# Rank sums moved to another PSUM bank, slot block placed ahead of the attention sum, last scatters taken earlier

## The chip, the cores and the metric

The kernel runs on one core of a Trainium2 chip. The metric is the device time of one execution in microseconds (us); lower is better. The engines are named as in the profile: PE (TensorE), PEld (its weight loads), DVE (VectorE), ACT (ScalarE), POOL (GpSimd), SP (SyncE).

## The reference

The program is one layer of a vision transformer on 64 images of 2x104x104, all in float32:

```python
h = tok(x, gamma, beta, W, b)            # 4 shifted copies + x, image norm, 8x8 patch convolution -> (64, 169, 128)
h = h + attn(layernorm(h), Wqkv, Wout, bout, proj)
h = h + ffn(layernorm(h), Wg, W, V, W2)

# attn: 8 heads of 64, q' = exp(q proj^T), k' = exp(k proj^T)
D_inv = 1.0 / (einsum('bhnf,bhf->bhn', q_prime, k_prime.sum(axis=2)) + 1e-06)
out = einsum('bhnf,bhfd->bhnd', q_prime, einsum('bhmf,bhmd->bhfd', k_prime, v)) * D_inv[..., None]

# ffn: 8 experts, the best 2 of each token, softmax of their two gate values as weights
topv, topi = top_k(x @ Wg, 2); w = softmax(topv)
y = sum_e gw[..., e] * (silu(x @ W[e]) * (x @ V[e])) @ W2[e]
```

## The kernel before

The work has two stages. The token stage goes through the 32 pairs of images in 35 steps (function `step(n, k, g, ...)`, written once for each engine), as a pipeline: in step n the conv and the first layer norm are done for pair n (flag `a`), keys, queries and the context of pair n-1 (`b`), the attention output, its sum and the gate values of pair n-2 (`c`, `mc`), and the sorting by expert of pair n-3 (`d`, `md`). Here k is n modulo 4. Steps 4 to 27 are six turns of a loop of four steps each; steps 0 to 3 and 28 to 34 are written out. Steps 32, 33 and 34 have no conv, and lack one more of the other parts each. The next images' patches are turned in pieces (`front(0)` to `front(3)`) in the steps with k = 1, 2 and 3. The step with k = 0 has instead ACT's sums over the next images (`image_sums`, two large activations).

The expert stage then runs 92 tiles of 256 rows through their experts. It reads the rows from a DRAM table `sorted_rows`, into which the token stage has written (scattered) each token twice, once for each of its experts.

Each engine takes its instructions strictly in the order of the program; semaphores join them. Nothing plans that order: it is the order of the code. The parts that the change touches are:

- `rank()` on PE (L545): two small matmuls into `ranks` (in PSUM bank 5 before) that count for each token how many tokens ahead of it have the same expert. It stands behind the output matmuls (L645) of the same step, which fill bank 7. In steps 33 and 34 it stands earlier, between filler matmuls (`idle_products`), in step 32 ahead of the context matmuls.
- `place()` on DVE (L995 to L1017), here called the slot block: nine small instructions. Three make the token's weights from `egap` (an ACT exponential, L1177), the other six read `ranks` and make the row numbers `sloti`. The last that needs the counts (L1010) counts `rank_read`.
- The attention sum on DVE (L946): two instructions that add bank 7 to `h1T` and count `attn_added`. PE's matmuls into `h2_rows` (L663, bank 2) wait for it; ACT copies `h2_rows` out (L1205), and DVE's second layer norm and gate choice (L800 to L970) read them. Bank 2 is also used by the three transposes L605, read by the first layer norm (`ln1_x`).
- `scatter()` on POOL (L1238): for each pair six indirect DMAs. POOL also makes the row copies (L1262 to L1266) and the two inverse roots of the layer norms (`root`, L1221 and L1223).
- At the end of the token stage PE issues 39 filler matmuls (L713) and then waits for the first tile's rows. SP loads these (L1327) when the table is made and when all scatters have landed:

```python
            sp.wait_ge(s("pads_out"), 16 * (1 + E))
            for q in range(2):
                sp.wait_ge(s(f"scattered{q}"), NPAIR // 2 * 96)
            expert_sync(sp, "rows", first)
```

## Time and profile before

| | |
|---|---|
| median of 3 runs | 1161.29 us (1161.08 to 1161.64) |
| profiled execution | 1161.64 us, its span 1159.8 us |
| busy in the span: PE | 1101.4 us (95%) |
| DVE | 880.8 us (76%) |
| POOL | 629.8 us (54%) |
| ACT | 562.0 us (48%) |
| granted PE clock | 0.991 of full speed |

All times in the rows are in us from the span's start unless marked ns. A row of the timeline is: start, duration, engine, line, operation, output<-inputs, and in brackets how long the engine stood idle before it and what released it. A few of an engine's like instructions in a row are merged (x2). `bank` stands for any PSUM bank, `attn` for the pieces of one SBUF tensor (q and k features, `h2` and others). The token stage lasts to about 694 us, the expert stage from there to the end.

### The profile page before, as it was taken

What the parts mean: (1) busy time and instruction counts of PE and PEld (TensorE: products, weight loads), DVE (VectorE), ACT (ScalarE), POOL (GpSimd) and SP (SyncE); (2) the same over time, 40 slices, a digit from 0 to 9 for tenths busy, and PEclk for the clock granted to TensorE, in tenths of its full rate; (3) what the DMA queues carried; (4) which work ended last, traced back from release to release, by engine and by line L of the source; (5) the groups of instructions that cost most, each with busy time, mean ns of one, the idle gap of its engine ahead of it and who ended that gap; (6) DMA issues with size and microseconds to landing.
All of it is one profiled execution on the core that took longest, in us unless ns stands there. A gap on an engine that the chain in (4) does not pass through costs nothing.

```text
span 1159.8 us, 30223 instructions
## 1 busy us (share of the span) xinstructions
PE 1101.4 (95%) x8672; PEld 935.7 (81%) x8673; DVE 880.8 (76%) x3310; ACT 562.0 (48%) x1307; POOL 629.8 (54%) x656
## 2 busy tenths in 40 slices
PE   3899999999999999999999789999999999999995
PEld 3667777777777777777777579999999999999995
DVE  5468887887888888878877657777777777777774
ACT  3444535436354354363344215555555555555552
POOL 0103445445445454444454463877777777777675
PEclk9899999999999999999999999999999999999998
DMA  8270131311301213101010332444434434344443
GB/s 167 44 200 21 34 76 32 78 30 32 80 30 43 67 34 76 32 30 34 28 34 30 109 88 42 55 55 55 55 50 56 54 53 55 53 57 55 54 56 30
DMA packets 76009, 65.58 MB, mean 57 GB/s; under 512 B 12338, under 2 KB 66802, under 8 KB 75926
## 3 DMA queue, kind: packets, MB, share of 16 engines
q0 software_dynamic: 32704, 24.99, 15.4%
q1 hardware_dynamic: 41990, 38.71, 13.9%
q10 hardware_dynamic: 1232, 0.85, 0.3%
q8 instruction: 42, 0.69, 0.3%
q14 instruction: 41, 0.34, 0.1%
HBM read 32.81 MB, written 31.71 MB: 56 GB/s over the span
## 4 chain that ended last, share of the span: by engine, by line
PE 81%; DVE 9%; issue 3%; DMA 3%; POOL 1%; ACT 1%; SPq 1%; POOLq 0%; DVEq 0%; ACTq 0%
PE bank L1353 21%; PE bank L1365 13%; PE bank L645 7%; PE bank L583 5%; PE bank L694 5%; PE bank L707 4%; PE bank L681 4%; PE bank L683 3%; PE bank L682 3%; PE bank L700 3%; DVE patches L794 2%; PE bank L447 2%; PE bank L576 2%; DMA out_rows<-yo,dest 2%; PE bank L1341 2%
## 5 line engine op out<-in xcount | busy, mean ns | idle before, releaser
L1480 POOL DMA_INDIRECT out_rows<-yo,dest x184 | 327.5, 1780 | 134.9 <-issue 91.0
L1353 PE MATMUL bank<-xT_e,wv 128*128 128x256 f32 x2208 | 288.2, 286 | 0.9 <-DVE xT_e L1430 0.9
L1353 PEld LDWEIGHTS bank<-xT_e,wv 128*128 128x128 f32 x2208 | 271.3, 189 | 1.2 <-DVE xT_e L1430 1.2
L1241 POOL DMA_INDIRECT sorted_rows<-xrow_all,sloti x192 | 191.9, 999 | 83.7 <-issue 54.1
L1404 ACT ACTIVATE sil<-bank 128x256 f32<-128x256 f32 x368 | 141.5, 385 | 162.0 <-PE bank L1353 141.8
L1365 PE MATMUL bank<-w,hid 128*128 x1472 | 179.8, 275 | 2.8 <-DVE hid L1437 2.8
L1365 PEld LDWEIGHTS bank<-w,hid 128*128 128x128 f32 x1472 | 171.5, 192 | 3.5 <-issue 3.3
L1437 DVE TENSOR_TENSOR hid<-sil,bank 128x256 f32<-128x256 f32 x368 | 145.0, 418 | 25.7 <-ACT sil L1404 23.2
L1419 DVE TENSOR_TENSOR wv<-wv_all,wv 128x1024 fp32r<-128x1024 f32 x92 | 112.8, 1226 | 68.0 <-issue 41.4
L1156 ACT ACTIVATE attn<-bank 128x256 f32<-128x256 f32 x128 | 49.5, 386 | 159.7 <-issue 118.8
L1388 ACT CAST wv<-wv_all 128x1024 fp32r x92 | 96.2, 1046 | 38.9 <-issue 30.0
L1262 POOL COPY xrow_all<-xrow_all 128x384 f32<-128x384 f32 x32 | 16.2, 507 | 159.8 <-issue 149.2
L583 PE MATMUL bank<-patches,wct 128*128 128x338 f32 x320 | 101.5, 465 | 0.0
L794 DVE TENSOR_TENSOR patches<-bank,gam 128x416 f32<-128x416 f32 (+3 forms) x160 | 71.8, 503 | 17.9 <-PE bank L447 17.0
L583 PEld LDWEIGHTS bank<-patches,wct 128*128 128x128 f32 x320 | 59.6, 194 | 28.9 <-issue 1.6
L645 PE MATMUL bank<-attn 128*128 128x169 f32 x512 | 81.4, 312 | 0.6 <-DVE attn L851 0.6
L707 PE MATMUL bank<-wvo,attn 128*64 128x136 f32 x1024 | 75.9, 287 | 2.3 <-ACT attn L1196 1.4
L645 PEld LDWEIGHTS bank<-attn 128*128 128x128 f32 x512 | 75.3, 192 | 2.0 <-DVE attn L851 0.8
L1221 POOL TENSOR_SCALAR vare<-mv 128x3 f32<-128x3 f32 x64 | 12.5, 195 | 113.5 <-issue 63.2
L1171 ACT ACTIVATE attn<-bank 128x512 f32<-128x512 f32 x96 | 57.5, 598 | 30.8 <-PE bank L683 29.3
L1151 ACT COPY attn<-bank 128x272 f32<-128x272 f32 x128 | 50.0, 390 | 42.7 <-PE bank L707 39.6
L707 PEld LDWEIGHTS bank<-wvo,attn 128*64 128x64 f32 x1024 | 56.7, 136 | 14.6 <-ACT attn L1151 6.9
(191 smaller groups left out, 1891.5 us busy)
## 6 DMA issues: line engine op xcount, KB each, us to landing
xr<-sorted_rows SPq DMA_DIRECT2D x92, 130.0 KB
raw<-in_x SPq DMA_DIRECT2D x64, 84.5 KB
raw<-in_x SPq DMA_DIRECT2D x60, 78.0 KB
out_rows<-attn SPq DMA_DIRECT2D x64, 58.5 KB
sorted_rows<-xrow_all,sloti POOLq DMA_INDIRECT x192
out_rows<-yo,dest POOLq DMA_INDIRECT x184
wv_all<-in_L_ffn_W SPq DMA_DIRECT2D x8, 256.0 KB, 6.4
wv_all<-in_L_ffn_V SPq DMA_DIRECT2D x8, 256.0 KB, 6.6
```

Of the source, the lines that this page charges most:

```text
L583: t = pe.matmul(bank[1][:, 0:PT], wct[:, q], patches[:, par, q, 2 * k:2 * k + 2].rearrange("p b t -> p (b t)"), start=(q == 0), stop=(q == 4))
L645: t = pe.matmul(bank[7][:, TOK * i:TOK * i + TOK], mm[:, pc, i, j, 0:D], qf[:, pc, j, TOK * i:TOK * i + TOK], start=(j == 0), stop=(j == 3))
L707: t = pe.matmul(o_[64 * (h % 2):64 * (h % 2) + 64, col:col + D + HEADS], gT[:, i, NF * h:NF * h + NF], wvo[:, h], start=True, stop=True)
L794: t = ve.tensor_tensor(dst[:, lo:hi], src[:, i0:i0 + hi - lo, :, dy:dy + NP1], gam[:, q, lo:hi].unsqueeze(2).to_broadcast([128, hi - lo, G ...
L1241: po.indirect_dma_start(sorted_rows, bass.IndirectOffsetOnAxis(sloti[:, p, j, ch:ch + 1], 0), xrow[:, p, j, ch], None).then_inc(s(f"scatte ...
L1353: q = pe.matmul(bank[fc][:, TT * m:TT * m + TT], wv[:, w, w_, m, cols], xT[:, p, x_], start=(w_ + x_ == 0), stop=(w_ == 1))
L1365: q = pe.matmul(bank[4 + p][:, D * a:D * a + D], hid[:, p, fc, 128 * a:128 * a + 128], w2[:, bass.ds(e, 1), fc].rearrange("p e n -> p (e n ...
L1388: ac.copy(wv[:, w, 0].rearrange("p m n -> p (m n)"), wv_all[:, bass.ds(e, 1)].rearrange("p e m n -> p (e m n)")).then_inc(s("w_high"), 1)
L1404: ac.activation(sil[:, fc % 2], bank[fc][:, 0:TT], ACT.Silu).then_inc(s("silu_done"), 1)
L1419: ve.tensor_tensor(wv[:, w, 1].rearrange("p m n -> p (m n)"), wv_all[:, bass.ds(e, 1)].rearrange("p e m n -> p (e m n)"), wv[:, w, 0].rear ...
L1437: ve.tensor_tensor(hid[:, p, fc], sil[:, fc % 2], bank[fc][:, TT:2 * TT], ALU.mult).then_inc(s("h_done"), 1)
L1480: po.indirect_dma_start(out, bass.IndirectOffsetOnAxis(dest[:, p, a:a + 1], 0), yo[:, p, a], None, compute_op=ALU.add).then_inc(s(f"added{ ...
```

## The change

`ranks` moves from bank 5 to bank 2. So `rank()` no longer waits for an exponential that reads bank 5 but for bank 2's last reader, the h2 matmuls wait in addition until `ranks` has been read, and the second query matmul group (`q_feature(1)`, bank 5) loses its wait. On DVE the slot block goes ahead of the attention sum. On POOL the held-over scatters wait for `d8_done` of one step earlier, they are held over only up to step 31, and from step 31 on each step scatters its own pair, with 1, 3, 2 and 1 of the three chunks ahead of the second root in steps 31, 32, 33 and 34.

```diff
-        ranks = bank[5][:, 0:(NCH + 1) * E]
+        ranks = bank[2][:, 0:(NCH + 1) * E]
@@ tensor
                 def rank():
                     pe.wait_ge(s("before_step"), NCH * (md + 1))
-                    if b:
-                        pe.wait_ge(s("k_exp"), NCH * mb + 2)
+                    if a:
+                        pe.wait_ge(s("ln1_x"), n + 1)
+                    else:
+                        pe.wait_ge(s("h2_copied"), n - 2)
+                        pe.wait_ge(s("logit_read"), n - 2)
...
-                    q_feature(0)
-                    at_least(pe, s("rank_read"), n - 3)
-                    q_feature(1)
+                    for j in range(2):
+                        q_feature(j)
...
                     if a:
                         pe.wait_ge(s("ln1_x"), n + 1)
+                    if d:
+                        pe.wait_ge(s("rank_read"), md + 1)
                     for ch in range(NCH):
                         t = pe.matmul(h2_rows[:, ch], ...)
@@ vector
+                if d:
+                    place(md, pd, 96 * half(-3))
                 if c:
                     ve.wait_ge(s("out_done"), mc + 1)
...
                     t.then_inc(s("attn_added"), 1)
-                if d:
-                    place(md, pd, 96 * half(-3))
@@ gpsimd
-                if 3 < n < NPAIR + 2:
-                    wait_alone(po, setup_met, (s("sloti_ready"), md), (s("w1_ready"), md), (s("d8_done"), md + 2))
+                if a and n > 3:
+                    wait_alone(po, setup_met, (s("sloti_ready"), md), (s("w1_ready"), md), (s("d8_done"), md + 1))
                     scatter(range(1), 1 - pd)
                     scatter(range(1, 2), 1 - pd, (0,))
...
-                if 3 < n < NPAIR + 2:
-                    if not a:
-                        po.wait_ge(s(f"scattered{1 - pd}"), 96 * ((md - 1) // 2) + 48)
+                if a and n > 3:
                     scatter(range(1, 2), 1 - pd, (1,))
                     scatter(range(2, NCH), 1 - pd)
-                late = n < NPAIR + 1
+                late = n + 1 < NPAIR
+                before_root = {NPAIR: 3, NPAIR + 1: 2}.get(n, 1)
...
                 if d and not late:
-                    scatter(range(1))
+                    scatter(range(before_root))
...
-                    scatter(range(1, NCH))
+                    scatter(range(before_root, NCH))
```

DVE's instructions in a step of the loop with k = 0, before (h1T is the attention sum, esum to sloti the slot block):

```order
L938 TENSOR_TENSOR xT<-bank,xT 128x384 [waits xT_high]
L946 SCALAR_TENSOR_TENSOR h1T<-bank,bout_sb,h1T 128x256 [waits out_done]
L946 SCALAR_TENSOR_TENSOR h1T<-bank,bout_sb,h1T 128x2x41
L999 TENSOR_SCALAR esum<-egap 128x3 [waits scattered1,egap_ready]
L1001 RECIPROCAL xrow_all<-esum 128x3 [waits esum_ready]
L1003 TENSOR_TENSOR xrow_all<-egap,xrow_all 128x3 [waits w0_ready]
L1007 TENSOR_TENSOR slots<-bank,cst 128x24 [waits rank_done]
L1009 COPY counts<-bank 128x8
L1010 CAST before<-before 128x8
L1012 TENSOR_TENSOR pslot<-slots,pick 128x48 [waits slots_ready]
L1014 TENSOR_REDUCE slotf<-pslot 128x6 [waits pslot_ready]
L1016 TENSOR_TENSOR sloti<-slotf,cst 128x6 [waits slotf_ready]
```

The same place in the changed kernel (its own line numbers):

```order
L942 TENSOR_TENSOR xT<-bank,xT 128x384 [waits xT_high]
L1003 TENSOR_SCALAR esum<-egap 128x3 [waits scattered1,egap_ready]
L1005 RECIPROCAL xrow_all<-esum 128x3 [waits esum_ready]
L1007 TENSOR_TENSOR xrow_all<-egap,xrow_all 128x3 [waits w0_ready]
L1011 TENSOR_TENSOR slots<-bank,cst 128x24 [waits rank_done]
L1013 COPY counts<-bank 128x8
L1014 CAST before<-before 128x8
L1016 TENSOR_TENSOR pslot<-slots,pick 128x48 [waits slots_ready]
L1018 TENSOR_REDUCE slotf<-pslot 128x6 [waits pslot_ready]
L1020 TENSOR_TENSOR sloti<-slotf,cst 128x6 [waits slotf_ready]
L952 SCALAR_TENSOR_TENSOR h1T<-bank,bout_sb,h1T 128x256 [waits out_done]
L952 SCALAR_TENSOR_TENSOR h1T<-bank,bout_sb,h1T 128x2x41
```

The nine instructions have changed places with the two of the attention sum; nothing else moves on DVE, and it is so in every step from 3 on.

POOL's instructions at the end of the token stage, from the last held-over scatters of step 33 to the copy of step 34, before:

```order
L1241 DMA sorted_rows<-xrow_all,sloti 89344x130 [waits scattered1]
L1241 DMA sorted_rows<-xrow_all,sloti 89344x130 x2
L1262 COPY xrow_all<-xrow_all 128x3x128 [waits tok_next,ln2_x,const_in]
L1264 COPY xrow_all<-tokid 128x3 x2
L1266 TENSOR_SCALAR tokid<-tokid 128x3 [waits row_ready,const_in]
L1241 DMA sorted_rows<-xrow_all,sloti 89344x130 [waits w1_ready,sloti_ready,const_in]
L1241 DMA sorted_rows<-xrow_all,sloti 89344x130
L1221 TENSOR_SCALAR vare<-mv 128x3 [waits ln2_x,ln2_mv,const_in]
L1223 TENSOR_TENSOR rstd<-vare,cst 128x3 [waits ln2_vare]
L1241 DMA sorted_rows<-xrow_all,sloti 89344x130 [waits sloti_ready,const_in]
L1241 DMA sorted_rows<-xrow_all,sloti 89344x130 x3
L1262 COPY xrow_all<-xrow_all 128x3x128 [waits tok_next,ln2_x,const_in]
```

The same place in the changed kernel (step 33, up to the copy of step 34):

```order
L1265 COPY xrow_all<-xrow_all 128x3x128 [waits ln2_x,const_in,tok_next,sloti_ready]
L1267 COPY xrow_all<-tokid 128x3 x2
L1269 TENSOR_SCALAR tokid<-tokid 128x3 [waits row_ready,const_in]
L1245 DMA sorted_rows<-xrow_all,sloti 89344x130 [waits w1_ready,sloti_ready,const_in]
L1245 DMA sorted_rows<-xrow_all,sloti 89344x130 x3
L1225 TENSOR_SCALAR vare<-mv 128x3 [waits ln2_x,ln2_mv,const_in]
L1227 TENSOR_TENSOR rstd<-vare,cst 128x3 [waits ln2_vare]
L1245 DMA sorted_rows<-xrow_all,sloti 89344x130 [waits sloti_ready,const_in]
L1245 DMA sorted_rows<-xrow_all,sloti 89344x130
L1265 COPY xrow_all<-xrow_all 128x3x128 [waits ln2_x,const_in,tok_next,sloti_ready]
```

Of pair 30's six scatters four now stand ahead of step 33's root and two behind it, where it was two and four; the six held-over ones ahead of the copy are gone from this step.

## Rows read from the trace of the kernel before

**Rows 1.** Busy time by stretch: stretch, length, busy (instructions) by engine, PEclk, DMA share, GB/s.
```profile
60.00:640.00 580.00, 569.31 (x4390) 422.59 (x4390) 469.11 (x2143) 265.79 (x689) 265.91 (x417) 1.00 0.20 51
640.00:650.00 10.00, 6.49 (x32) 5.04 (x33) 6.28 (x29) 2.46 (x7) 4.63 (x6) 1.00 0.89 244
696.00:697.00 1.00, 1.00 (x7) 1.00 (x7) 1.00 (x1) 0.00 (x0) 0.00 (x0) 0.50 0.26 91
698.00:700.00 2.00, 2.00 (x18) 2.00 (x17) 0.86 (x4) 1.27 (x3) 0.00 (x0) 0.89 0.00 0
696.00:1159.00 463.00, 450.34 (x3862) 449.54 (x3861) 346.57 (x917) 259.54 (x549) 327.53 (x184) 0.99 0.39 52
```

**Rows 2.** Timeline of DVE in step 20 (k = 0), around the attention sum.
```profile
421.67 0.56 DVE L938 TENSOR_TENSOR xT<-bank,xT 128x384 fp32r<-128x384 f32 x1 [0.51 <-issue]
422.29 0.70 DVE L946 SCALAR_TENSOR_TENSOR h1T<-bank,bout_sb,h1T 128x256 f32<-128x256 f32 x2
422.90 0.16 DVE L999 TENSOR_SCALAR esum<-egap 128x3 f32<-128x3 f32 x1
...
424.18 0.22 DVE L740 TENSOR_SCALAR part<-colsum,cst 112x2 f32<-112x2 f32 x1
```

**Rows 3.** Timeline of PE in the same step.
```profile
421.75 0.26 PE L550 MATMUL bank<-both,whole_numbers 128*128 128x24 f32 x1
...
423.96 0.96 PE L663 MATMUL bank<-ident_gate,h1T 128*128 128x136 f32 x6
```

**Rows 4.** Timeline, DVE and PE in steps 6 and 18 (k = 2).
```profile
153.14 0.70 DVE L946 SCALAR_TENSOR_TENSOR h1T<-bank,bout_sb,h1T 128x256 f32<-128x256 f32 x2 [0.75 <-PE bank L645]
...
154.89 0.87 PE L663 MATMUL bank<-ident_gate,h1T 128*128 128x136 f32 x6
...
383.60 0.70 DVE L946 SCALAR_TENSOR_TENSOR h1T<-bank,bout_sb,h1T 128x256 f32<-128x256 f32 x2 [0.81 <-PE bank L645]
...
385.56 0.87 PE L663 MATMUL bank<-ident_gate,h1T 128*128 128x136 f32 x6
```

**Rows 5.** Timeline, DVE and PE in step 28, the first written out behind the loop.
```profile
576.14 0.70 DVE L946 SCALAR_TENSOR_TENSOR h1T<-bank,bout_sb,h1T 128x256 f32<-128x256 f32 x2 [0.31 <-issue]
...
578.17 0.96 PE L663 MATMUL bank<-ident_gate,h1T 128*128 128x136 f32 x6
```

**Rows 6.** Waits of POOL, 60 to 690 us: total, times, longest.
```profile
POOL sorted_rows L1241 <- PE bank L576: 20.5, 16, 1.4
```

**Rows 7.** Timeline of PE at the end of the token stage.
```profile
674.97 17.08 PE L713 MATMUL bank<-cst 128*128 128x256 f32 x78
694.18 0.41 PE L1341 MATMUL bank<-cst,xr 128*128 128x128 f32 x2 [2.13 <-DMA xr<-sorted_rows]
695.51 2.93 PE L1353 MATMUL bank<-xT_e,wv 128*128 128x256 f32 x12 [0.92 <-DVE xT_e L1430]
```

**Rows 8.** Chain that ended last, around the first tile's rows: start, duration, what.
```profile
689.52 2.30 DMA sorted_rows<-xrow_all,sloti
...
692.05 1.99 DMA xr<-sorted_rows
```

**Rows 9.** Timeline of POOL in steps 33 and 34.
```profile
671.51 1.00 POOL L1241 DMA_INDIRECT sorted_rows<-xrow_all,sloti  x1 [3.39 <-DVE sloti L1016]
...
680.34 0.60 POOL L1262 COPY xrow_all<-xrow_all 128x384 f32<-128x384 f32 x1
...
682.81 1.00 POOL L1241 DMA_INDIRECT sorted_rows<-xrow_all,sloti  x1 [0.56 <-issue]
```

**Rows 10.** Timeline of DVE in steps 33 and 34.
```profile
662.70 1.94 DVE L851 TENSOR_TENSOR attn<-attn,bank 128x338 f32<-128x338 f32 x4
...
671.81 0.32 DVE L803 BATCH_NORM_AGGREGATE mv<-bns 128x2 f32<-128x6 f32 x3
...
675.13 0.16 DVE L856 TENSOR_TENSOR gaps<-gap,rstd 128x3 f32<-128x3 f32 x1 [0.46 <-POOL rstd L1223]
...
677.39 0.17 DVE L1016 TENSOR_TENSOR sloti<-slotf,cst 128x6 uint32<-128x6 f32 x1
```

## The prediction

> **What bounds the kernel now.** I read the page's busy shares first: PE is busy for 95% of the span and no other engine for more than 76%. Then busy time by stretch: from 60 to 640 us PE works 569.3 of 580 us, in the expert stage 450.3 of 463 us, both at practically the full clock [rows 1]. So in both stages PE's own work sets the time. What any other engine does earlier there brings nothing, and what makes PE stop is paid in full. In between lies one stretch where PE is not the bound, the end of the token stage. There the chain that ended last runs from POOL's last scatter through its landing (2.30 us) and the load of the first tile's rows (1.99 us) to PE's first transpose at 694.18 [rows 7, 8]. PE has fillers until 674.97 + 17.08 = 692.05 and then stands for 2.13 us [rows 7]. The clock falls to half behind that pause: 0.50 at 696 us, 0.89 from 698 to 700 [rows 1]. The sum has therefore three places: what the new order costs PE in the steady steps, what the scatters give at the end, and what the clock does behind it. I go by the profiled execution (1161.64 us, of which 1.8 us lie outside its span) and take off 0.35 us at the end, since the median is 1161.29.
>
> **Steady steps, the slot block ahead of the attention sum.** In step 20, DVE ends xT's low part at 422.23, starts the sum at 422.29, then the block at 422.90, and the instruction behind the block starts at 424.18 [rows 2]. The block thus takes 424.18 - 422.90 = 1.28 us. PE's h2 matmuls, which need the sum, start at 423.96 [rows 3], while the sum was done at 422.29 + 0.70 = 422.99: a slack of 0.97 us. DVE came late to the sum in this step (no idle time stands before L946), so the whole block now comes in front of it. The sum ends at 422.29 + 1.28 + 0.70 = 424.27, and with 0.05 us to PE the matmuls start at 424.32, which is 0.36 us later than before. Behind h2, PE goes on in order with matmuls that waited for nothing, and what follows (ACT's copy, DVE's second norm) hangs on h2 itself, so I see nothing that gives the 0.36 us back. The loop has six steps with k = 0, hence 6 x 0.36 = **2.2 us lost**.
>
> In the other steps DVE has idle time ahead of the sum (0.81 us in step 18, 0.75 in step 6, 0.31 in step 28 [rows 4, 5]), and the block's first three instructions fit in it. Its other six wait for the rank matmuls, which end 1.95 us ahead of h2 in step 20 (421.75 + 0.26 to 423.96) [rows 3] and stand at the same distance, or further, in the other steps. The six need about 0.9 of the block's 1.28 us, the sum 0.70 and the signal 0.05, together 1.65 us: no stall, with 0.3 us to spare in steps 28 to 31 and more elsewhere. One thing speaks against that. In step 18 the sum starts at 383.60 although DVE had been idle for 0.81 us and PE had already gone over to its next matmuls; I can't tell from the trace what held it. If that hold falls on the block as a whole, the sum ends at 383.60 + 1.28 + 0.70 + 0.05 = 385.63 against h2 at 385.56, and in step 6 at 155.17 against 154.89 [rows 4]. So the six steps with k = 2 cost between 0 and 6 x 0.28 = 1.7 us. I take the row of step 18, 0.07 x 6 = **0.4 us lost**. Steps with k = 1 and 3 come out without a stall either way.
>
> **Edits on PE at nothing.** The query matmuls' wait for `rank_read` goes, but the block is over by 424.18 in step 20 [rows 2], and that group comes only behind h2 and all the context matmuls, so it never held PE; h2's new wait for the same count is met before the sum is done, as the block stands ahead of it on DVE. The rank matmuls wait for `ln1_x`, which the transposes ahead of them in PE's order wait for too. In steps 33 and 34 they wait for ACT's copy and the gate values of the step before, both done before DVE makes the choice on which they wait anyway.
>
> **POOL in the steady steps, at nothing.** Sixteen times POOL waited for `d8_done`, 20.5 us in total, at most 1.4 us at once [rows 6]. That wait goes, the scatters start that much earlier. PE never waits for them, and the first root behind them is waited for by DVE only for its own length.
>
> **The end of the token stage.** In step 33 DVE is done with its normalising at 662.70 + 1.94 = 664.64 [rows 10] and then idle; the rank matmuls of that step are done by then. So pair 30's slots are ready at about 666.0 and not just before 671.51, where POOL now waits for them [rows 9]. POOL can issue four scatters, each (689.52 - 682.81) / 5 = 1.34 us after the other [rows 8, 9], from 666.2 to 671.6, and is free when the second norm's moments are there (671.81 + 0.32 = 672.13 [rows 10]). The root then ends at about 673.4, so DVE's 0.46 us of idle time before L856 goes, and the last slots come at 677.39 + 0.17 - 0.43 = about 677.1. POOL has only two scatters and the copies between the root and these: 673.6 + 2 x 1.34 gives 676.3, the copies took 682.81 - 680.34 = 2.5 us up to the start of the next scatter [rows 9], so the last six start at about 678.8 and not at 682.81. That is 4.0 us earlier. The rows for the first tile would be there at 694.18 - 4.0 = 690.2.
>
> But PE is in its fillers until 692.05, and their start hangs on the choice of pair 31, which nothing here moves. The 4.0 us are worth only what PE stood: 2.13 less 0.05, **2.1 us gained**. What is late next are the fillers, with 1.9 us of margin over the rows; so contention between the scatters and the other DMAs there may cost up to that and shows nowhere. What I cost at nothing here: in step 31 two scatters of pair 28 come ahead of the second root and delay it by about 0.8 us, but DVE needs that root only behind the whole reciprocal chain of step 32.
>
> **The clock behind it.** With no pause at 692, PE has only the wait between transposes and the first expert matmul (0.92 us [rows 7]) left. Before, the expert matmuls ran from 695.51 to 698 at half clock and for 2 us at 0.89: 2.5 x 0.5 + 2 x 0.11 = 1.5 us lost. From 640 to 650 us PE was busy for only 6.49 of 10 us and kept its clock [rows 1]; the new pause is much shorter than that idle time. So I take **1.5 us gained**; the bounds are 0 and 1.5.
>
> **The sum.** -2.1 - 1.5 + 2.2 + 0.4 = -1.0 us; 1161.64 - 1.0 = 1160.6, less 0.35: **1160.3 us** as a median. Its own range, with the k = 2 term from 0 to 1.7 and 0.5 us either way at the end, is 1159.4 to 1162.0.
>
> **Rivals.**
> *The stalls don't reach the end (faster).* The block's time could shrink where it now stands, or later idle time of PE (10.7 us from 60 to 640 [rows 1]) could take up a delay. For it: 0.36 us is little. Against it: no wait of PE there is longer than some tenths, and all hang on PE's own progress. Then only the gains stand: 1161.29 - 3.6 = 1157.7.
> *The clock falls all the same.* The two waits of the first tile could be enough. Then 1160.3 + 1.5 = 1161.8.
> *The block is longer in its new place (slower).* POOL's scatters of 1.00 us [rows 9] lie shortly before; if DVE's block is held by half of one, 0.5 us, each k = 0 step costs 0.86 and each of steps 28 to 31 about 0.2 us: 5.2 + 0.8 - 3.6 = +2.4, and with the hold of step 18 on top, 6 x 0.57 more: +5.8. So 1163.7 to 1167.1; it decides from 0.15 us per block on, since the six k = 0 steps then eat the 1.0 us. Against it: POOL's scatters of a step are over when DVE reaches this place, before and after the change.
> The Trainium skill ("SBUF — State Buffer", section "Who interferes with whom") has a rule for this: DVE and GpSimd share a port pair, and whichever of two such instructions starts first blocks the other for its whole length. The rule is for DVE instructions with two SBUF inputs against a GpSimd one that reads SBUF, or DVE copies in a two-port mode; the block has some of the first kind, so by it a block could be held by up to one scatter. The trace doesn't bear it out where it can be seen: the block of rows 2 takes 1.28 us, as in the other steps.
> *The end isn't shortened.* If the six last scatters still end the stage as late as before (say, DMAs that queue up), only the losses stand: 1161.3 + 2.6 = 1163.9.
>
> **How the numbers follow.** Forecast 0.43, faster rival 0.24, clock falls 0.15, longer block 0.13, end not shortened 0.05. A measurement of this kernel can tell about 0.2% (2.3 us) from no change: below 1159.0 is faster, above 1163.6 slower. The faster rival gives 0.24 and the forecast's lower edge 0.03, so 0.27 faster; the longer block without its lower edge, and most of the last, 0.16 slower; 0.57 the same. The range that leaves out some 2 in 10 goes from 1157.5 to 1163.3.
>
> **What would show it.** In the changed kernel, in steps with k = 0: L946's counterpart without idle time, starting about 1.3 us later against its step, and PE idle about 0.4 us before h2, put down to it; no such idle time with k = 1, 3 and in steps 28 to 31; with k = 2 at most 0.3 us. At the end: the last scatter issued near 686, fillers to about 692 (plus the 2.6 us lost before), the first transpose right behind them with no wait on a DMA, and a granted clock of 1.0 from there on. If PE still waits for rows, or the clock is at half behind them, the end was read wrongly; if the wait before h2 is absent or over 0.6 us, the block was.

## The result, and the profile after

The changed kernel takes 1214.88 us (median of 4 runs, 1208.42 to 1216.46) against 1161.47 us (1161.08 to 1164.39) for the kernel before in the same session: 1.0444 times as long, 95% interval 1.0401 to 1.0485. The prediction of 1160.3 us, with a range to 1163.3, was wrong by 54.6 us. No rival named the mechanism.

The profiled execution has a span of 1206.3 us against 1159.8. The busy shares hide the loss: PE is at 93% of the span, after 95%. The busy time by stretch shows it (columns as in [rows 1]):

```profile
60.00:640.00 580.00, 545.66 (x4082) 404.89 (x4081) 437.42 (x2005) 248.72 (x643) 246.61 (x389) 0.98 0.17 48
```

PE works 545.7 of 580 us, where it worked 569.3 before [rows 1], and finishes 4082 instructions in that stretch where it finished 4390. The steps have become longer. The waits of the changed kernel say at which instruction (engine, line, who released it; total us, times, longest):

```profile
DVE dsum L874 <- remote: 44.8, 15, 5.8
PEld bank L529 <- DVE rparts L894: 36.7, 16, 4.3
PE bank L529 <- DVE rparts L894: 32.0, 16, 4.0
```

Neither the first nor the others of that size exist in the kernel before, where the wait of this DVE instruction was put down to PE's bank (21.5 us in 25 times) and PE waited for `rparts` once, 2.5 us. "Remote" means that the profile knows no owner for what released it. So 15 times DVE starts the reciprocal chain (`dsum`, `rden`, `rparts`) late, and behind it PE stands until the chain is through. L874 waits for one thing only, the count `d8_done`. PE raises it behind its smallest matmuls (L576, in the changed kernel L578), which make the denominators of the attention; I call them d8. The numbers of matmuls below are the profile's instructions, of which each float32 matmul of the program makes two. Here is step 18 (k = 2) of the changed kernel, PE, POOL and DVE:

```profile
387.63 0.80 PE L578 MATMUL bank<-attn 128*32 128x86 f32 x32
388.36 3.11 PE L585 MATMUL bank<-patches,wct 128*128 128x338 f32 x10
394.03 0.42 PE L529 MATMUL bank<-rparts,pick_head 104*128 104x340 f32 x1 [2.07 <-DVE rparts L894]
...
387.10 0.88 POOL L1227 TENSOR_TENSOR rstd<-vare,cst 128x3 f32<-128x3 f32 x1
388.18 1.06 POOL L1245 DMA_INDIRECT sorted_rows<-xrow_all,sloti  x1 [0.20 <-issue]
389.55 0.96 POOL L1245 DMA_INDIRECT sorted_rows<-xrow_all,sloti  x1 [0.30 <-issue]
390.81 0.95 POOL L1245 DMA_INDIRECT sorted_rows<-xrow_all,sloti  x1 [0.30 <-issue]
...
391.11 0.25 DVE L874 TENSOR_SCALAR dsum<-bank 128x86 f32<-128x86 f32 x1 [3.30 <-remote]
```

And the same place in the same step of the kernel before:

```profile
371.29 0.80 PE L576 MATMUL bank<-attn 128*32 128x86 f32 x32
372.94 1.06 POOL L1241 DMA_INDIRECT sorted_rows<-xrow_all,sloti  x1 [1.29 <-PE bank L576]
372.16 0.25 DVE L870 TENSOR_SCALAR dsum<-bank 128x86 f32<-128x86 f32 x1 [0.69 <-PE bank L576]
```

Before, d8's 32 matmuls end at 372.09, DVE goes on 0.07 us later, and POOL's scatter starts 0.86 us behind d8, having waited for it. After, the scatter starts at 388.18, which is 0.25 us ahead of d8's end (388.43), and DVE starts 2.68 us behind that end. The semaphore records beside the instructions agree: the count that DVE waits for is raised at 391.08. In both kernels DVE and ACT raise their counts within 0.02 us of an instruction's end, in these steps too; only PE's are late. I call this distance from d8's end to the start of `dsum` the hold.

Read step by step (the start of h2 to the next start of h2), the 52.9 us that the stretch from step 2 to step 33 has grown by are: the six steps with k = 2 23.0 us (3.6 to 3.9 each, hold 2.65 to 2.74), the six with k = 3 14.0 us (1.7 to 1.9 in four, 3.5 in two, hold 1.9 to 2.0), steps 29 to 31 10.6 us (holds 2.66, 4.66, 2.68), steps 32 and 33 4.4 us, and the six k = 0 steps 1.0 us. Steps with k = 1 have no hold and lose nothing past the first. Where PE's clock stays at 1.00, a step grows by 0.1 to 0.3 us less than its hold. In nine of the steps up to 31 (all six with k = 2, two with k = 3, step 30) the clock falls behind the pause, and they grow by another 1.5 to 1.8 us. Here the stretches in front of h2 of steps 11 and 15, both with k = 3 and a hold of 1.9 to 2.0 us, and one in step 18:

```profile
238.78:262.37 23.59, 21.33 (x155) 16.07 (x153) 17.81 (x77) 7.26 (x21) 9.04 (x14) 0.93 0.08 26
323.21:345.00 21.79, 19.73 (x154) 14.73 (x153) 17.55 (x77) 7.25 (x21) 9.04 (x14) 1.00 0.09 28
394.00:398.00 4.00, 3.79 (x13) 3.26 (x14) 2.57 (x11) 0.59 (x3) 1.08 (x2) 0.61 0.79 189
```

(The sixth column from PE's busy time on is the granted clock. In step 18 it is 0.61, against 1.00 from 387 to 394.) So of the 48 us of the held steps up to 31 about 14 are the clock, and the rest the holds themselves.

At the end of the token stage the forecast held. Compare with [rows 7, 8]:

```profile
734.69 7.29 PE L717 MATMUL bank<-cst 128*128 128x256 f32 x33
742.12 0.41 PE L1344 MATMUL bank<-cst,xr 128*128 128x128 f32 x2
743.45 1.70 PE L1356 MATMUL bank<-xT_e,wv 128*128 128x256 f32 x12 [0.92 <-DVE xT_e L1433]
```

```profile
735.17 4.47 DMA sorted_rows<-xrow_all,sloti
739.87 2.12 DMA xr<-sorted_rows
```

The first fence is the timeline of PE, the second the chain that ended last (start, duration, what). PE no longer waits for the rows, the first expert matmuls take 1.70 us and not 2.93, and from h2 of step 33 to the end of the span it is 3.4 us less (490.3 to 486.9), where 3.6 were forecast. But the chain shows that the last scatter takes 4.47 us to land, not 2.30. The two profiled executions also differ by 3.0 us ahead of h2 of step 2, which the later runs put between 74 and 80 us whatever the kernel: 52.9 - 3.4 - 3.0 = 46.5 us is the difference of their spans.

### The profile page after: what moved, and what is told of

Read it like the earlier page. It is cut to its first block, busy times and chain, and to the rows that moved or that the text cites. A ratio compares the mean times of both kernels' runs of the same rounds, so it can differ in the third digit from the quotient of the medians.

```text
span 1206.3 us, 30227 instructions
## 1 busy us (share of the span) xinstructions
PE 1119.9 (93%) x8672; PEld 949.0 (79%) x8673; DVE 878.5 (73%) x3310; ACT 561.3 (47%) x1307; POOL 627.1 (52%) x656
## 4 chain that ended last, share of the span: by engine, by line
PE 67%; DVE 16%; issue 5%; another core or an unknown queue 4%; DMA 2%; POOL 2%; ACT 1%; SPq 1%; POOLq 0%; DVEq 0%; ACTq 0%
PE bank L1356 20%; PE bank L1368 13%; PE bank L647 5%; PE bank L698 4%; DVE patches L798 3%; PE bank L685 3%; PE bank L711 3%; PE bank L687 3%; PE bank L686 3%; PE bank L704 2%; DVE rparts L888 2%; PE bank L447 2%; PE bank L585 2%; DVE rden L876 2%
## 5 line engine op out<-in xcount | busy, mean ns | idle before, releaser
L711 PE MATMUL bank<-wvo,attn 128*64 128x136 f32 x1024 | 76.4, 288 | 6.2 <-ACT attn L1155 4.0
L529 PE MATMUL bank<-rparts,pick_head 104*128 104x340 f32 x128 | 47.5, 372 | 33.7 <-DVE rparts L894 32.0
```

Of the source, the lines that this page charges most:

```text
L711: t = pe.matmul(o_[64 * (h % 2):64 * (h % 2) + 64, col:col + D + HEADS], gT[:, i, NF * h:NF * h + NF], wvo[:, h], start=True, stop=True)
```

## Experiments

The theory (H): the relaxed wait lets the held-over scatters start just ahead of the end of d8's matmuls, and PE's counts are then raised late. The rivals: the slot block's new place with the ranks in bank 2 (P), and the regrouped scatters of the last steps (T). "Before" below has a median of 1161.3 to 1161.5 us over 15 to 29 runs, beside e1 to e12; single executions lie up to 4 us below it and 6 above (one, at 1244.94 us and a granted clock of 0.85, is left out of the ratios). Beside e13 to e16 stands a single execution of before (1165.3 us for e13 and e14, 1160.8 for e15 and e16). A kernel given as "one run" is one execution, and I read its rows more than its time.

### Which part of the change

**e1**, the changed kernel with one number put back:

```
-  wait_alone(po, ..., (s("d8_done"), md + 1))
+  wait_alone(po, ..., (s("d8_done"), md + 2))
```

> The changed kernel with one number put back: POOL's held-over scatters wait again for the d8 count of the step they stand in (md + 2) and not for that of the step before. Theory H (the loss comes from scatters that start ahead of PE's d8 increment, which is then posted 2 to 5 us late): all the long idle time of DVE's L874 goes, the steps with k = 2 and 3 take as long as before, what is left is the gain at the end of the token stage (3.4 us) against 0.15 to 0.20 us in each of the six k = 0 steps (1.0 us): 1158 to 1160 us, ratio 0.997 to 0.999. Rival P (the slot block's new place on DVE, with the ranks in bank 2, makes the loss): stays at 1208 to 1216 us. Rival T (the regrouped scatters of the last steps make it): also stays, but only the steps from 29 on carry a loss, which is at most 15 us, so it can't be the whole.

Measured: 1160.54 us (10 runs), ratio 0.9997 (0.998 to 1.0015). No wait of `dsum` is put down to "remote", all steps up to 31 have holds of 0.07 to 0.15 us, steps with k = 2 and 3 are as long as before to 0.1 us, those with k = 0 (steps 4 to 24) 0.18 to 0.21 us longer. 54.3 us (1214.88 to 1160.54) hang on this number. The time lies just above what H expected, since steps 32 and 33 are 3.6 us longer than before (see e4).

**e2**, the kernel before with the opposite edit (`md + 2` to `md + 1`), nothing else:

> The kernel before with one number changed: POOL's held-over scatters wait for the d8 count md + 1 in place of md + 2; nothing else. Theory H: the scatters start when POOL has finished the root ahead of them, in steps with k = 2 and 3 before PE's d8 matmuls end; DVE's dsum then starts 2 to 3 us after their end and the time is 1200 to 1217 us, ratio 1.035 to 1.048. Rival P or T: 1160 to 1162 us, as before, since neither the block nor the last steps are touched.

Measured: 1214.64 us, ratio 1.0478 (1.0436 to 1.0521). Its waits:

```profile
DVE dsum L870 <- remote: 50.0, 16, 5.8
PE bank L529 <- DVE rparts L890: 36.2, 16, 5.6
```

So the number alone makes a loss of that size, without the block, the bank or the regrouping. P and T fall as its cause. (The sixteenth hold is in step 32, 3.38 us: this kernel still has held-over scatters there.)

**e3**, the changed kernel without any wait of these scatters for d8:

> The changed kernel without any wait of POOL's held-over scatters for d8_done. The count md + 1 that it waited for there was reached a step earlier, so the scatters start at the same times as in the changed kernel. If the start time of the scatters against PE's d8 matmuls is what counts (theory H), the time and the idle time of DVE's dsum stay: 1208 to 1216 us, 40 to 50 us put down to 'remote'. If instead it was POOL's having to look at a count that PE is about to raise (rival W), the holds go and the time falls to 1157 to 1162 us.

Measured: 1206.81 us, one run. The waits are those of the changed kernel:

```profile
DVE dsum L874 <- remote: 42.8, 15, 3.8
```

The scatters start at nearly the same times (0.22 to 0.24 us ahead of d8's end in the steps with k = 2) and the holds are the same there (2.64 to 2.67), so looking at PE's count has no part in it. W falls.

**e10**, everything of the change but POOL's part:

> The change without POOL's part: the slot block ahead of the attention sum in all steps, the ranks in bank 2 and PE's waits as changed, POOL word for word as before. From the traces so far each k = 0 step loses 0.18 to 0.20 us (six in all) and the others nothing: +1.1 us in the loop. In steps 32 to 34 the slots come earlier, but POOL's order hardly uses it: 0 to 1 us gained. 1161 to 1163 us, ratio 1.000 to 1.0015. If the block costs what the prediction took for it (0.36 + 0.4): +2.6, 1163 to 1164 us.

Measured: 1159.49 us (12 runs), ratio 0.9981 (0.9964 to 0.9999). The k = 0 steps lose 0.17 to 0.20 us each. It ends better than I expected. The last scatter is issued 17.2 us behind the start of the last h2 matmul of step 33 and not 19.3, and PE's first transpose comes 1.6 us earlier behind it (2.0 in the changed kernel). So most of what the end can give comes with the earlier slots alone.

**e4**, only POOL's regrouping of the last steps, on the kernel before:

> The kernel before with only POOL's part for the last steps (scatters of a pair held over only while there is a next step of the loop, three or two of them ahead of the second root in steps 32 and 33), the block and the ranks as before, d8 count md + 2. The block of steps 32 and 33 still stands behind the attention sum. All theories: no loss in the loop. Pair 30's slots are then ready about 0.7 us after the attention sum's place, so most of the 4 us on POOL stays, the fillers bound the end and the gain is 2.1 to 3.6 us: 1157.7 to 1159.5 us. If the steps 29 to 31 themselves gain nothing or lose from two scatters ahead of the root, 1161.

Measured: 1167.04 us (6 runs), ratio 1.0064 (1.0038 to 1.009): slower, which no expectation had. Its steps 32 and 33 are 2.7 and 4.9 us longer than before. The same steps in e1 show why; POOL, ACT and PE in step 32:

```profile
653.37 0.95 POOL L1245 DMA_INDIRECT sorted_rows<-xrow_all,sloti  x1 [0.30 <-issue]
654.62 0.96 POOL L1245 DMA_INDIRECT sorted_rows<-xrow_all,sloti  x1 [0.30 <-issue]
655.89 0.96 POOL L1245 DMA_INDIRECT sorted_rows<-xrow_all,sloti  x1 [0.31 <-issue]
...
658.81 0.67 ACT L1155 COPY attn<-bank 128x272 f32<-128x272 f32 x2 [4.50 <-remote]
...
659.24 1.18 PE L711 MATMUL bank<-wvo,attn 128*64 128x136 f32 x8 [4.59 <-ACT attn L1155]
```

L711 raises a count with every eighth matmul. The first of step 32 was in time (ACT's first copy starts at 653.53); the second and third, whose matmuls ended at 653.90 and 654.66, were raised at 658.78 and 658.92, behind the last scatter. In the kernel before no scatter ran beside these matmuls; the regrouping puts four there. It is the same hold at another place: T is not the cause of the 53 us, but it is a second, smaller loss of the same kind (here 1167.04 against 1161.39 us).

### What makes the hold

**e9**, the changed kernel with a GpSimd copy of 0.49 us ahead of the held-over scatters:

```
   wait_alone(po, ..., (s("d8_done"), md + 1))
+  po.tensor_copy(pause[:], cst[:, 0:384])
```

> The changed kernel with one GpSimd copy of 128 x 384 (0.50 us in the trace) ahead of the held-over scatters, into a tile that nobody reads; the waits stay relaxed (d8 count md + 1). The first scatter of the steps with k = 2 and 3 and of steps 29 to 31 then starts 0.2 to 0.4 us behind the end of the d8 matmuls and not 0.17 to 0.31 us ahead of it. If it is the start of a scatter just ahead of an increment of PE that holds the increment: no hold in the loop (d8 to dsum 0.07 to 0.15), about 1160 to 1163 us, though POOL is busier than in any other version. If it were enough that scatters run near d8 (their number or their traffic): holds as in the changed kernel, over 1195 us.

Measured: 1163.07 us, one run. Step 19 (k = 3):

```profile
392.98 0.80 PE L579 MATMUL bank<-attn 128*32 128x86 f32 x32
394.06 1.06 POOL L1246 DMA_INDIRECT sorted_rows<-xrow_all,sloti  x1 [0.18 <-issue]
393.85 0.25 DVE L875 TENSOR_SCALAR dsum<-bank 128x86 f32<-128x86 f32 x1
```

The scatter starts 0.28 us behind d8's end, in the other steps that had lost 0.14 to 0.28 us, and no step up to 31 has a hold. Half a microsecond of pause on an idle engine saves over 40 us. All other scatters of the changed kernel are still there.

**e14**, the same with a copy of a quarter the size:

> As e9, with a copy of 128 x 96 in place of 128 x 384 (an estimate from the 0.49 us of the large one and the 0.15 us of a 128 x 3 copy: about 0.25 us), so that the first scatter starts within 0.1 us of the end of the d8 matmuls. Theory H (a count is held only if the scatter has already started when PE's matmul ends): steps in which the scatter starts behind the end have no hold, those in which it starts ahead of it have the whole one (1.9 to 4.7 us), no size in between; 1160 to 1195 us by how many steps fall on which side. If the hold grows with the overlap: small holds of 0.2 to 0.8 us in many steps.

Measured: 1176.65 us, one run. Neither all nor nothing. With e9, e14, the changed kernel and e16 (below) the holds can be ordered by how far the scatter's start lies ahead of the end of the small matmuls:

| start ahead of their end | hold | where |
|---|---|---|
| -0.14 to -0.28 us | 0.07 to 0.15 (none) | e9 |
| -0.03 to -0.05 | 0.86 to 0.93 | e14, k = 3 |
| 0.02 to 0.04 | 0.54 to 0.56 | e14, k = 2 |
| 0.10 to 0.12 | 1.62 to 1.63 | e14, steps 29 to 31 |
| 0.17 to 0.18 | 1.90 to 1.98 | changed, k = 3 |
| 0.24 to 0.25 | 2.65 to 2.74 | changed, k = 2 |
| 0.31 to 0.33 | 2.66 to 2.80, twice 4.15 | changed, steps 29 and 31; e16, k = 3 |
| 0.38 to 0.48 | 4.1 to 4.4 | e16, k = 2 and steps 29 to 31 |

In each kind of step the hold grows with the overlap, but for steps 29 to 31 of e16 beside its k = 2 steps, and from 0.1 us of it on is some 9 to 15 times as long. What is not explained by it: the k = 3 steps of e14 have 0.9 us with the scatter just behind the end (ends of matmuls are modelled, so a few hundredths either way mean little), and step 30 of the changed kernel has 4.66 us at 0.25 (e13 has 4.69 there), where the k = 2 steps have 2.7.

**e13**, the count of d8 raised by the first patch matmul behind it:

> The changed kernel with the d8 count raised not by the last of the 32 small d8 matmuls (128 x 32 x 86) but by the first patch matmul behind them (128 x 128 x 338), in all steps of the loop; POOL's wait stays relaxed. In the traces so far q and k products of PE that ended 0.2 to 0.5 us behind a scatter's start were never posted late, while d8, the output sums and the ranks (all small matmuls) were. If it is the kind of the matmul that carries the count (theory K): no hold, dsum 0.1 to 0.4 us behind the matmul, 1159 to 1164 us. If it is the time of the count against the start of the scatter (theory H): the count now comes 0.5 to 0.7 us behind the scatter's start, where nothing is known; held again by 1 to 2.5 us if the window reaches that far, 1190 to 1210 us.

Measured: 1221.3 us, one run. In the steps without a hold the count comes 0.73 us later, as it must. In the steps with one, `dsum` starts at the same distance from d8's end as before (k = 2 2.64 to 2.70 in five of six, k = 3 2.00). In four it comes later, 3.4 us behind d8 in steps 6, 29 and 31 and 4.69 us in step 30. In most steps, then, what is late is not d8's own count, but whatever PE raises until a common moment. Theory K, as I had put it (the carrier decides), falls. The time lies above what H said too, as the count also comes later in the steps without a hold.

**e15 and e16** put large or small matmuls between d8 and its count, with the scatters delayed as in e9:

```
+  for _ in range(4):    # e15
+      t = pe.matmul(bank[7][:, 256:512], mm[:, pc, 0, 3, 0:128], qf[:, pc, 3, 0:256], start=True, stop=True)
...
+  for r in range(16):   # e16
+      t = pe.matmul(bank[7][quad:quad + SUMS, 256:256 + PART], mm[:, pc, 0, 3, D:], qf[:, pc, 3, 0:PART], start=True, stop=True)
   t.then_inc(s("d8_done"), 1)
```

> As e9 (scatters 0.14 to 0.3 us behind d8, no hold), with four large matmuls (128 x 128 x 256, about 0.11 us each) behind d8, whose last one raises the count; their result is read by nobody. The count now falls some 0.2 us behind the start of the scatter in the steps with k = 2 and 3. Baseline without any hold: 1163 + 30 x 0.45 = about 1176 us. Theory B (what is late is a burst of many small matmuls, each of whose ends is slow while a scatter runs: d8 32 in 0.8 us, output sums, m, ranks; few large ones are not): hold under 0.5 us, 1176 to 1180 us. Theory H (any count inside the first part of a scatter is late): holds of 1 to 2.7 us in those 15 steps, 1190 to 1215 us.

> As e15, with sixteen small matmuls (128 x 32 x 86, as d8's own, about 0.4 us in all) in place of the four large ones. The time and the place of the count are the same, only kind and number differ. Theory B: 8 or so of them end while the scatter runs, hold of 1.5 to 2.7 us in 15 steps, 1195 to 1215 us. Theory H: the same as e15, whatever that is.

Measured: 1218.14 us and 1261.27 us, one run each. The totals mislead, and the rows have to be read. First e15, then e16, both in step 18 (k = 2):

```profile
398.60 0.80 PE L579 MATMUL bank<-attn 128*32 128x86 f32 x32
399.33 2.00 PE L582 MATMUL bank<-attn 128*128 128x256 f32 x8
399.60 1.06 POOL L1248 DMA_INDIRECT sorted_rows<-xrow_all,sloti  x1 [0.18 <-issue]
400.96 0.95 POOL L1248 DMA_INDIRECT sorted_rows<-xrow_all,sloti  x1 [0.30 <-issue]
401.36 0.25 DVE L877 TENSOR_SCALAR dsum<-bank 128x86 f32<-128x86 f32 x1 [2.58 <-PE bank L582]
```

```profile
411.29 0.80 PE L579 MATMUL bank<-attn 128*32 128x86 f32 x32
411.91 0.77 PE L583 MATMUL bank<-attn 128*32 128x86 f32 x32
412.29 1.06 POOL L1249 DMA_INDIRECT sorted_rows<-xrow_all,sloti  x1 [0.18 <-issue]
417.00 0.25 DVE L878 TENSOR_SCALAR dsum<-bank 128x86 f32<-128x86 f32 x1 [5.53 <-remote]
```

In e15 the large matmuls cost 1.9 us a step and not 0.45 (each of the four is two instructions of 0.25 us), which makes the 55 us over e9; I had mis-sized them. The sixteen small ones of e16 cost 0.6 us a step and not 0.4. But there is no hold in any step up to 31: `dsum` starts 0.04 to 0.11 us behind the last of them, though its count was raised with a scatter 1.7 us old and a second one running. In e16 a scatter starts with some of the small matmuls still to end, and the hold is 2.7 to 4.4 us in 15 steps and 4.0 in step 32. So the kind of matmul that ends while a scatter runs decides whether a hold begins (theory B): 128 x 32 x 86, which start 0.02 us apart, begin one, 128 x 128 x 256, 0.25 us apart, do not. The more of the small ones end in a scatter, the later the count: d8's 32 ends lie within 0.53 us, so a start 0.25 us ahead of the last catches some sixteen. This also fits what was not held in the kernel before: the key products, few and large, raise their counts within the first 0.9 us of a group's first scatter in 25 places, none of them late. One reserve: the count of e15 comes at another moment of the scatters than that of e16 (1.7 against 0.3 to 0.5 us behind the first start), so kind and moment are not wholly separated. Size and rate are not separated either, since the smaller matmuls also follow each other faster.

But large matmuls that come behind a held burst are late as well. In step 18 of the changed kernel the last patch matmul (128 x 128 x 338) ends at 391.47 and its count is raised at 392.62. The next query product ends at 391.96, and ACT, which waits for it, starts at 392.69:

```profile
391.63 0.33 PE L687 MATMUL bank<-xT,wqp 128*128 128x362 f32 x1
392.69 0.39 ACT L1160 ACTIVATE attn<-bank 128x256 f32<-128x256 f32 x1 [4.44 <-issue]
```

In all 15 held steps the patch count is 0.4 to 1.6 us late, in e16 1.1 to 1.4. In e9, e15 and the kernel before, with scatters beside the same matmuls but no held burst ahead, it is never late by more than 0.02 us where the trace has its record.

The Trainium skill ("Perfetto Trace Analysis", section "Tensor Engine Instruction (MATMUL, LD_WEIGHTS)") says that a matmul's end in the profile is computed from its size, and that the semaphore update follows once PSUM has acknowledged the writes. The rows agree that the two can part: ends at 388.43, count at 391.08. It also means that the real ends of the matmuls in the hold aren't known; PE may have been slow itself, or only its updates. That is left open, and so is whether the recording of the trace has a part in it.

**e5 and e6** ask whether SyncE's stores matter. Each burst of eight stores of h2 takes 4.97 us of issue, and the scatters start inside it. (Without the stores, e5 has no wait of ACT for them either.)

> The changed kernel without SyncE's eight stores of h2 per step (that part of the output is not written). In the trace SyncE issues them in a burst of 4.97 us behind ACT's copy of h2, and in the steps that lose time POOL's first scatter starts 2.6 to 3.4 us into the burst with PE's d8 matmuls ending 0.15 to 0.3 us later; the count is posted 1.9 to 4.7 us late. Theory S (an increment of PE that ends while a scatter and a burst of stores run at once is posted late): all holds go, also those of steps 32 and 33; the time falls to 1152 to 1160 us, DVE's L874 put down to 'remote' to under 2 us. Rival R (a scatter alone holds PE's increment that ends in it): the holds stay, 1195 to 1216 us.

> The changed kernel in which SyncE waits with each burst of stores until DVE's dsum of the next step has started, so that the burst lies behind the d8 matmuls (all eight stores still issued). Theory S: the d8 count is no longer held (d8 to dsum 0.07 to 0.15 us in all steps, as before); the burst now runs beside the second and third scatter, so that an increment of PE behind it (queries, conv, output) may be held in its place; 1155 to 1190 us. Rival R: d8 is held as in the changed kernel, 1200 us or more.

Measured, one run each: 1188.68 us without the stores, 1180.48 with all of them one `dsum` later. Theory S falls, though its range for e6 had the time: the holds stay. But they are not what R said either. Those with k = 3 shrink from 1.98 to 1.15 us and those of steps 29 to 31 from 2.66, 4.66 and 2.68 to 1.82, 1.84 and 1.82. With k = 2 the next images' loads follow at once in e5, and five of the six holds are as long as ever (2.56 to 2.72); in e6 all six are 1.80 to 1.84. So scatters make the hold, and other DMA issue by SyncE at the same time adds 0.8 to 2.8 us. In e6 the steps thus lose 1.6 us (k = 2, once 2.8) and 0.8 us (k = 3), also because the clock mostly stays up (0.990 of full speed over the span, 0.976 in the changed kernel). Half of the loss would have gone with the stores moved, which touches no wait of PE, DVE or POOL.

### The end of the token stage, without the hold

**e7** keeps from the change only what helps the end and meets no burst of small matmuls: the block ahead of the attention sum in steps 32 to 34, and in step 33 four in place of two scatters of pair 30 ahead of the second root. **e11** and **e8** are e7 with 41 and 35 fillers in place of 39, **e12** is the kernel before with 44.

```
+  if d and not a:
+      place(md, pd, 96 * half(-3))        # ahead of the attention sum
...
-  scatter(range(1))
+  scatter(range(1 + (n == NPAIR + 1)))    # ahead of the second root
...
-  scatter(range(1, NCH))
+  scatter(range(1 + (n == NPAIR + 1), NCH))
```

> The kernel before with the two parts of the change that help the end and can't meet a burst of stores: in steps 32 to 34 the slot block ahead of the attention sum, and in step 33 four in place of two scatters of pair 30 ahead of the second root; the loop and the held-over scatters of steps 32 and 33 as before. Theory: steps to 32 as before to 0.05 us each, step 33 at most 0.5 us longer, last scatter some 2.5 us earlier, fillers bound, clock 1.00 behind them: 1157 to 1158.5 us, ratio 0.9965 to 0.998. If an increment of PE is held in step 33 as in the changed kernel (2 to 3 us): 1160 to 1161 us.

> The same with 35 in place of 39 fillers (4 x 0.44 = 1.75 us less). If the rows of the first tile are there 2.5 us before the fillers' old end, PE goes on 1.7 us earlier: 1155.5 to 1157 us, ratio 0.995 to 0.9965. If they are there only 1 us before, half of it, and a short wait on the rows appears again.

> The kernel with the end's parts alone (e7), with 41 in place of 39 fillers. In e7 the fillers ended 21.9 us behind h2 of step 33 and the rows were there at 22.8, so PE stood for 0.87 us and ran the first expert matmuls at half clock (x12 in 2.28 us, in the changed kernel 1.70). With two more fillers (0.88 us) PE goes over without a pause: the same start of the expert stage, no half clock behind it, 1.0 to 1.5 us less than e7: 1156 to 1157.5 us, ratio 0.995 to 0.997. If the clock behind the fillers does not hang on the pause: as e7, or 0.1 us longer.

> The kernel before with 44 in place of 39 fillers, nothing else: they cover the 2.13 us that PE stood there (5 x 0.44 = 2.2 us). The rows of the first tile come no earlier, so all that can be gained is the half clock behind the pause (x12 in 2.93 against 1.70 us and what follows): 1.2 to 1.6 us, 1159.7 to 1160.3 us, ratio 0.9985 to 0.999. If the pause and the clock are not connected: 1161.3 to 1161.6 us.

| kernel | median us (runs) | ratio | 95% |
|---|---|---|---|
| e7 | 1157.90 (10) | 0.9972 | 0.9952 to 0.9992 |
| e11, 41 fillers | 1157.95 (12) | 0.9968 | 0.9951 to 0.9984 |
| e8, 35 fillers | 1159.44 (12) | 0.9984 | 0.9969 to 1.0000 |
| e12, before with 44 | 1159.58 (12) | 0.9985 | 0.9965 to 1.0004 |

e7 and e11 are faster than the kernel before by about 0.3%, with intervals clear of 1; those of e8 and e12 are not. The steps of e7 up to 32 are as before to 0.12 us, step 33 is 0.11 us longer. Taking fillers away (e8) gives nothing, and its chain says why. (L1343 is PE's first transpose of the rows.)

```profile
681.76 4.51 DMA sorted_rows<-xrow_all,sloti
686.48 2.13 DMA xr<-sorted_rows
688.75 0.42 PE bank L1343 x2
```

The last scatter is issued 15.5 us behind the start of the last h2 matmul of step 33 (19.3 before), but takes 4.51 us to land and not 2.30. The likely reason is that it now follows closely on the DMAs that fill the pads of `sorted_rows`: these are issued until 679.9, 1.8 us ahead of it, before until 5.5 us ahead. No run separates this. PE's first transpose comes 22.5 us behind that h2 matmul, where it came at 24.0. Of the 4 us on POOL only 1.2 (e7), 1.5 (e8) and 2.0 us (changed kernel) come through, no more than the fillers leave.

The clock behind the fillers does hang on the pause. In e7 PE stands 0.87 us and its first twelve expert matmuls take 2.29 us; in e11 and e12 it stands 0.48 and 0.11 us, and they take 1.70 us. The windows behind the fillers, e7 from 691 us, e12 from 696 us:

```profile
691.00:697.00 6.00, 4.70 (x25) 4.50 (x26) 3.09 (x7) 2.43 (x5) 0.00 (x0) 0.72 0.13 41
```

```profile
696.00:700.00 4.00, 2.99 (x23) 2.79 (x24) 2.56 (x6) 1.40 (x5) 0.00 (x0) 1.00 0.14 37
```

Between e7 and e11 this is worth almost nothing, since PE also starts 0.4 us later: from h2 of step 33 to the end of the span they take 488.3 and 488.1 us, and their medians are equal. Between the kernel before and e12 it is 490.3 and 488.3 us, near the 1.2 to 1.6 us expected; the medians differ by 1.7 us, which is not clear of noise.

## Why the prediction was wrong

- **Where it failed: "POOL in the steady steps, at nothing".** I read [rows 6] as a wait of 20.5 us whose removal gives POOL earlier scatters that nobody waits for. That PE never waits for them is true. But the wait also kept each scatter 0.86 us clear of PE's burst of small matmuls. Without it the scatters of 15 steps start 0.17 to 0.31 us ahead of that burst's end, PE's counts come 1.9 to 4.7 us late, and DVE's reciprocal chain and PE behind it stand: 52.9 us from step 2 to 33. I did not ask what the earlier transfers would run beside. e2 makes the loss with this edit alone, e1 and e9 take it away.
- **The same hold was in my rows.** In [rows 4] I noted that DVE starts the sum of step 18 at 383.60 though it had been idle and PE had gone on, "I can't tell from the trace what held it". The records of that place show PE's count of the output sums raised 0.36 to 0.73 us late in the k = 2 steps (and 0.34 to 0.40 us in those with k = 0 and 1), with a scatter beside their last matmuls, as in step 18:

```profile
380.56 2.48 PE L645 MATMUL bank<-attn 128*128 128x169 f32 x16
381.73 0.96 POOL L1241 DMA_INDIRECT sorted_rows<-xrow_all,sloti  x1 [0.30 <-issue]
```

  The matmuls end at 383.04, the count is raised at 383.57, the sum starts at 383.60. With k = 3 the last scatter ends 1 us ahead of the matmuls, and the count is in time. These matmuls are 128 x 128 x 169, 0.14 us apart, and so lie between d8's and those of e15. I priced the symptom, took it for a property of DVE's instruction, and did not ask which of the other costs at nothing would meet it.
- **Step 31's scatters "at nothing"** failed for the same reason. They delay PE's counts of L711 and not only the root: in e1 steps 32 and 33 together lose 3.6 us, in the changed kernel 4.4, in e4 7.6.
- **Steady steps, k = 0:** the place was right and the size was not: 0.15 to 0.20 us for each of steps 4 to 24 and not 0.36. h2 starts 0.05 us behind the sum, as forecast, and nothing is given back behind it. What was mis-sized is where the block starts. I put it at the place of the sum, 0.62 us behind the start of `xT`'s low part in step 20; in the changed kernel it starts 0.47 us behind it (445.85 against 445.38), the sum ends 2.43 us behind it and not 2.60, and h2 comes 2.49 us behind it, before 2.29. 1.0 us and not 2.2.
- **k = 2:** no loss from the block's place (e1: -0.01 to 0.01 us), 0.4 forecast. **k = 1 and 3:** none, right. **Edits on PE:** at nothing, right (e10).
- **The end:** 3.4 us gained against 3.6, the fillers bound and the clock is at 1.00. One term in it was mis-sized: POOL's 4.0 us were to bring the rows at 690.2, 1.9 us ahead of the fillers' end. The scatters' landing grew from 2.30 to 4.47 us, so the rows come at 741.99, where the fillers end at 741.98. The whole margin was used up and nothing beyond it. That the sum held here is luck.
- **The clock:** the link to the pause is as I took it, but one reason for it was weak. I argued that PE kept its clock through 640 to 650 us with far more idle time [rows 1]. That was luck: in e12, whose instructions there are the same, the clock falls to 0.58 from 645 to 650 us and step 32 is 1.7 us longer. I also looked for the clock at the end alone; in the held steps it took 1.5 to 1.8 us nine times.
- **The rival on the slower side**, the longer block, rested on scatters that delay DVE's block, with the Trainium skill's rule beside it ("SBUF — State Buffer", section "Who interferes with whom"). That "the trace doesn't bear it out" was no test: before the change no scatter runs beside the block in 31 of 32 steps. Where DVE does work beside a scatter, the trace agrees with the rule in part. The casts of `rparts` (L884) take 0.19 to 0.20 us each alone and up to 0.46 us beside a scatter; in step 18 one that started at 373.58 lasted until 374.00, where the scatter ended, and each of the 29 that take over 0.3 us ends within 0.01 us of a scatter's end. The products of L890, with two inputs in SBUF, take 0.24 us either way, at most 0.30. This is no part of the loss: in step 18 the chain takes less time after the change (`rparts` 0.83 and 1.00 us, before 1.05 and 1.00), as its scatters are over by then. The collision that cost the time was one of POOL with PE's counts.

## What to carry to other kernels

A wait that costs its own engine nothing may be what keeps its next transfers apart from another engine's work: before relaxing it, look in the trace at what the earlier start would fall on, and treat every unexplained tenth of a microsecond between an instruction's end and its waiter's start as a price list for that overlap. Here, a GpSimd scatter must not start while PE is ending a burst of small matmuls on whose count somebody waits; if it can't be ordered behind them, half a microsecond of padding on the idle engine does it. Where a stage's end is shortened by issuing DMAs earlier, take their landing time from a place with as much other traffic, not from the old, quiet end.

## What the runs showed of the hardware

- An indirect DMA that GpSimd issues beside small matmuls (128 x 32 x 86, 32 in 0.80 us) makes PE's semaphore counts late by a multiple of the overlap: 0.55 us for 0.03, 1.63 for 0.11, 2.7 for 0.25, 4.3 for 0.38. Eight matmuls of 128 x 128 x 256 beside scatters made none late (e15), but the count of the ten of 128 x 128 x 338 behind a held burst is 0.4 to 1.6 us late. DVE's and ACT's are not touched in the steps up to 31 (in step 32 of e1 two of DVE's were late by 0.55 and 0.65 us), and PE's following instructions go on in the profile meanwhile.
- DMA issue by SyncE at the same time lengthens the hold: 1.15 to 1.98 us (k = 3), 1.84 to 4.66 in step 30.
- A cast on DVE from SBUF to SBUF (32 x 84) takes 0.20 us alone and up to 0.46 us beside a scatter, with whose end it ends.
- The profile puts such a wait down to "remote", as it finds no instruction that ended when the count came.
- A pause of 2.5 us at PE leads to the lower clock in one execution and not in another of the same instructions (step 32: 1.00 in the kernel before, 0.58 in e12).
